# A fused attention and FFN layer: roots on GpSimd, copies shared between VectorE and ScalarE, and one PSUM pool of seven banks

**Profile.** The page is one execution under the profiler, slowest core; times in us unless marked ns, Lnnn a source line. Parts: engine busy times, 40 slices in busy tenths (PEclk is TensorE's granted clock), DMA queues, the critical chain, the costliest instruction groups (busy, mean ns, idle before and its releaser), DMA issues.

```text
span 414.4 us, 10576 instructions
## 1 busy us (share of the span) xinstructions
PE 348.2 (84%) x4430; PEld 177.9 (43%) x4430; DVE 311.5 (75%) x811; ACT 279.5 (67%) x248; POOL 9.7 (2%) x34
## 2 busy tenths in 40 slices
PE   0439948999989998989989999999999999966093
PEld 0324532544534543545434445544444543445062
DVE  4898889769899989886985575899793077287934
ACT  1018707989977796786997777888898999820030
POOL 7100000000000000000000000000000000000000
PEclk9999976999999998999999999999999999996556
DMA  7000000000000000000000000000000001000001
GB/s 201 10 0 2 3 1 0 4 2 2 2 2 0 2 3 0 2 4 0 3 2 0 2 2 2 2 2 2 2 0 3 2 2 28 3 2 25 0 2 51
DMA packets 6677, 3.89 MB, mean 9 GB/s; under 512 B 1062, under 2 KB 6502, under 8 KB 6630
## 3 DMA queue, kind: packets, MB, share of 16 engines
q1 hardware_dynamic: 5766, 2.73, 2.4%
q10 hardware_dynamic: 864, 0.49, 0.4%
HBM read 2.17 MB, written 1.05 MB: 8 GB/s over the span
## 4 chain that ended last, share of the span: by engine, by line
PE 47%; DVE 38%; issue 9%; ACT 3%; DMA 1%; DVEq 1%; ACTq 0%
PE o_acc L943 20%; PE scores L906 8%; ACT probs L855 3%; PE scratch L982 3%; PE scratch L1034 3%; PE scratch L1012 2%; DVE q_tmp L1106 2%; DVE q_tmp L1104 2%; DVE q_tmp L1098 2%; PE scratch L1049 2%; DVE qs L1090 2%; PE scratch L1000 2%; DVE o_sb L1272 1%; DVE q_tmp L1100 1%; PE scores L911 1%
## 5 line engine op out<-in xcount | busy, mean ns | idle before, releaser
L855 ACT ACTIVATE probs<-scores 128x1536 f32<-128x1536 f32 (+1 forms) x231 | 272.1, 1237 | 110.6 <-PE scores L906 41.9
L943 PE MATMUL o_acc<-probs,Vg 128*32 128x256 f32 (+1 forms) x2304 | 153.1, 380 | 1.3 <-ACT probs L855 0.8
L906 PE MATMUL scores<-QT_global,KT_g 32*128 32x512 f16 (+3 forms) x640 | 84.2, 362 | 5.1 <-ACT probs L855 4.3
L943 PEld LDWEIGHTS o_acc<-probs,Vg 128*32 128x32 f32 x2304 | 59.1, 110 | 57.5 <-issue 30.4
L906 PEld LDWEIGHTS scores<-QT_global,KT_g 32*128 32x128 f16 x640 | 20.8, 92 | 67.0 <-issue 33.2
L1034 PE MATMUL scratch<-wguT,xqT 128*128 128x352 f32 x64 | 24.3, 487 | 3.0 <-DVE h L1400 2.1
L1272 DVE STREAM_TRANSPOSE o_sb<-o_acc 128x512 f32<-128x512 f32 x16 | 11.4, 714 | 18.7 <-PE o_acc L943 18.4
L921 PE MATMUL scores<-eye,causal 32*128 32x128 f16 x256 | 18.1, 222 | 0.0
L1000 PE MATMUL scratch<-ident,k_wide_global 128*128 128x128 f16 x64 | 6.4, 266 | 13.8 <-DVE q_stack_global L1220 10.8
L1000 PE MATMUL scratch<-ident,k_wide_local 128*128 128x128 f16 x64 | 6.1, 243 | 11.5 <-DVE q_stack_local L1220 10.5
L1034 PEld LDWEIGHTS scratch<-wguT,xqT 128*128 128x128 f32 x64 | 10.2, 188 | 11.4 <-DVE h L1400 3.8
(11 more groups left out here) (160 smaller groups left out, 433.6 us busy)
## 6 DMA issues: line engine op xcount, KB each, us to landing
x_sb<-in_L_attn_hidden SPq DMA_DIRECT2D x4, 256.0 KB, 4.1
out<-x_sb SPq DMA_DIRECT2D x4, 256.0 KB, 2.3
rope_sb<-rope_tables ACTq DMA_DIRECT2D x1, 256.0 KB, 3.9
hq<-in_L_ffn_w_gate SPq DMA_DIRECT2D x1, 176.0 KB
hq<-in_L_ffn_w_up SPq DMA_DIRECT2D x1, 176.0 KB
wd_raw<-in_L_ffn_w_down SPq DMA_DIRECT2D x1, 176.0 KB, 5.2
l_wq_raw<-in_L_attn_l_wq ACTq DMA_DIRECT2D x1, 64.0 KB, 3.7
g_wq_raw<-in_L_attn_g_wq SPq DMA_DIRECT2D x1, 64.0 KB, 3.4
```

The source lines that it names most:

```text
L855: nc.scalar.activation(probs[:, u["slot"]:u["slot"] + nb, 0:wide], scores[:, u["bank"]:u["bank"] + nb, 0:wide], ACT.Exp, scale=EXP_SCALE). ...
L906: mm = nc.tensor.matmul(scores[:, u["bank"] + i, p.col:p.col + size], KT["global"][rows, p.g, 0, p.k0:p.k0 + P], qt[:, p.lo:p.hi], start=j ...
L943: mm = nc.tensor.matmul(o_acc[RQ * i:RQ * (i + 1), lo:hi], v, probs[:, plan.slot_of[RG * n + i], at:at + hi - lo], start=q.first and part ...
```

**Timings so far.**

| engine | busy us | share | instructions |
|---|---|---|---|
| TensorE (PE) matmul | 348.2 | 84% | 4430 |
| VectorE (DVE) | 311.5 | 75% | 811 |
| ScalarE (ACT) | 279.5 | 67% | 248 |
| GpSimd (POOL) | 9.7 | 2% | 34 |

**Reference program.**

```python
xn = _layernorm(x)
# attention branch
a = xn + global_latent_attn(rmsnorm(xn, norm1_w), ...)   # causal over all 2048 tokens
a = a + local_gqa_attn(rmsnorm(a, norm2_w), ...)         # each query sees the last 32 tokens
# both: q, k = rope(q, k); q, k = qk_norm(q), qk_norm(k); softmax(q k / sqrt(8)) v; @ wo
# FFN branch, every linear with blockwise fp4 quantisation (blocks of 16) of both operands
f = fp4_linear(silu(fp4_linear(xn, w_gate)) * fp4_linear(xn, w_up), w_down)
out = x + a + f
...
def qk_norm(x):
    return x * jax.lax.rsqrt(jnp.mean(x * x, axis=-1, keepdims=True) + EPS)
```

**Patch.**

- Every reciprocal square root becomes one GpSimd power with exponent -0.5, ordered by the planner.
- Copies out of PSUM, the squares ahead of a root, some products with one factor per row, and the copies that make the stacked q and k may run on either VectorE or ScalarE. The planner gives them to ScalarE when no exponential is due before they end and VectorE has other work or is busy.
- The seven banks form one pool. A unit takes the longest free run of up to three banks, and starts only with at least two; other products take one free bank, from the ends first.
- The residual sum of x, the FFN and the first attention is made ahead of the last output projection, which then adds into it.
- Local attention of chunks 1 to 3 (before: 2 and 3) waits until all global attention has been chosen; the planner's ranks and window for the FFN are changed.

```diff
-SETS = (3, 2)
-SCRATCH = 7 - sum(SETS)
+BANKS = 7
+UNIT, LEAST = 3, 2
...
-LATE_LOCAL = NC - 2
+LATE_LOCAL = NC - 3
...
-PATIENCE = 0.7
+PATIENCE = 0.3
+HELP_LATE, HELP_BUSY = -0.3, 0.3
+POW_FIXED, POW_EACH, POOL_CONSTANTS = 0.4, 0.01, 9.0
...
-FFN_FROM, FFN_TO = 60.0, 260.0
-QK_RANK, PV_RANK = 1.25, 1.4
-BLOCK_PACE, KEYS_LEAD = 0.45, 30.0
+FFN_FROM, FFN_TO = 20.0, 360.0
+QK_RANK, PV_RANK = 1.25, 1.8
+BLOCK_PACE, KEYS_LEAD = 0.5, 40.0
...
+    def free_run(self, t):
+
+        best = (0, 0)
+        for lo in range(BANKS):
+            n = 0
+            while n < UNIT and lo + n < BANKS and self.bank_free[lo + n] <= t:
+                n += 1
+            if n > best[1]:
+                best = (lo, n)
+        return best
+
+    def free_bank(self, t):
+
+        free = [b for b in range(BANKS) if self.bank_free[b] <= t]
+        return min(free, key=lambda b: (min(b, BANKS - 1 - b) if b < BANKS - 1 else -1, -b)) if free else None
...
     def make_unit(self, t):
         n = len(self.units)
-        room = SETS[n % 2]
+        bank, room = self.free_run(t)
...
-                and (n < 2 or (len(self.exp_end) > n - 2 and self.exp_end[n - 2] <= t))):
+                and (n < 2 or (len(self.exp_end) > n - 2 and self.exp_end[n - 2] <= t))
+                and self.free_run(t)[1] >= min(LEAST, RG * len(self.quads) - self.next_block)):
...
+    def help_step(self, t, wanted):
...
+            mine = self.reader.get(item) == "ACT"
+            step = steps(item)[op]
+            others += 2 if mine else step[0] is not None and self.step_ready(item, op, "DVE") <= t
+            if self.reader.get(item, "ACT") == "ACT" and len(step) == 3 and self.step_ready(item, op, "ACT") <= t and t + step[2] <= wanted + HELP_LATE:
+                found.append((self.pressing(name, item, "ACT"), name, item, op))
+        if not found or (others < 2 and self.free["DVE"] <= t + HELP_BUSY):
+            return False
...
+                return nc.gpsimd.tensor_tensor(small[k][1][:, 0:n], small[k][0][:, 0:n], minus_half[:, 0:n], ALU.pow)
...
             def scores_of(u):
-                n = u["n"]
-                if n >= 2:
-                    pe.wait_ge(exp_done, n - 1)
+                for user in u["before"]:
+                    if user[0] == "exp":
+                        pe.wait_ge(exp_done, user[1] + 1)
+                    else:
+                        for signal, count in seen.item(*user):
+                            pe.wait_ge(signal, count)
...
-                if kind == "final":
-                    c = item[1]
-                    dve.wait_ge(dve_done, max(made("wo", "local", c), made("down", tiles_of(c)[-1] // 2)))
-                    return v.tensor_tensor(x_sb[:, chunk(c), :], x1[:, chunk(c), :], x_sb[:, chunk(c), :], ALU.add)
+                    for signal, count in seen.item("sum", c):
+                        dve.wait_ge(signal, count)
+                    return v.tensor_tensor(x_sb[:, chunk(c), :], x_sb[:, chunk(c), :], b, ALU.add)
+                if kind == "sum":
```

More of the change, by code:

```diff
@@ L186, in make_chains @@
     post = [x for c in range(NC) for x in (("wo_turn", "local", c), ("wo", "local", c))]
-    final = [("final", c) for c in range(NC)]
+    final = [("sum", c) for c in range(NC)]
     ffn = [x for m in range(3) for x in (("quant_w", m), ("turn_w", m))] + ffn_before(0) + ffn_gates(0)
@@ L233, in four, with act, by_tile, power @@
     return 0.2 + n / 3840
+def act(n):
+    return 0.18 + n / 1200
+def by_tile(n):
+    return n * (act(P) + 0.09)
 def chained(times):
     return [(t, (i - 1,) if i else ()) for i, t in enumerate(times)]
-def dve_ops(item):
+SQUARES, REDUCE, ROOT, ADD = 0, 2, 4, 7
+Q_NORMED, K_NORMED, K_HIGH, Q_HIGH, K_LOW, K_WIDE, Q_LOW, Q_TWICE = range(8, 16)
+def power(n):
+    return POW_FIXED + POW_EACH * n
+def rope_steps(nt):
+    n = nt * (QC + KC)
+    small, q, k = 0.16 + n / 8 / 960, n * 4 // 5, n // 5
+    made = [(one(n), (), act(n)), (one(n), ()), (one(n), (SQUARES,)), (small, (REDUCE,)),
+            (None, (3,), None, power(n // 8)), (one(n // 2), ()), (one(n // 2), ()), (one(n), (1, 5, 6))]
+    return made + [(one(q), (ADD, ROOT)), (one(k), (ADD, ROOT)), (two(k), (K_NORMED,), act(k)),
+                   (two(q), (Q_NORMED,), act(q)), (one(k), (K_HIGH,)), (four(8 * 2 * k), (K_HIGH, K_LOW), act(8 * 2 * k)),
+                   (one(q), (Q_HIGH,)), (four(2 * q), (Q_HIGH, Q_LOW), act(2 * q))]
+def steps(item):
     kind = item[0]
@@ L244, in dve_ops @@
         n = SIZES[item[2]]
+        small = 0.17
         ops = [(0.29, ()) for _ in range(n)] + [(0.18, (i,)) for i in range(n)]
-        ops += [(0.17, tuple(range(n, 2 * n)))] * 2 + [(0.17, (2 * n, 2 * n + 1))]
-        ops += [(0.17, (2 * n + 1 + i,)) for i in range(1, RSQRT)]
-        return ops + [(0.36, (2 * n + 1 + RSQRT,)) for _ in range(n)]
+        ops += [(small, tuple(range(n, 2 * n)))] * 3 + [(None, (2 * n, 2 * n + 1), None, power(2 * n))]
+        ops += [(one(P * n), (2 * n + 2,), by_tile(n))]
+        return ops + [(one(P * n), (2 * n + 3, 2 * n + 4), by_tile(n))]
     if kind == "norm":
-        n = tokens(item[2])
-        return chained([one(n), one(n)] + [0.17] * (1 + RSQRT) + [one(n)])
+        n = SIZES[item[2]]
+        wide = one(P * n)
+        return [(wide, (), act(P * n)), (wide, (0,)), (0.17, (1,)), (None, (2,), None, power(n)), (wide, (3,), by_tile(n))]
     if kind == "xn":
-        return [(0.36, ())] * SIZES[item[1]]
+        n = SIZES[item[1]]
+        return [(one(P * n), (), by_tile(n))]
     if kind == "rope":
[L255 to L262, removed]
+        return rope_steps(SIZES[item[2]])
     if kind == "q_turn":
@@ L265, in dve_ops @@
     if kind == "k_turn":
-        return ([(0.18, ())] if item[1] == "local" and item[2] else []) + [(two(2 * tokens(item[2])), ())]
+        n = 2 * tokens(item[2])
+        return ([(0.18, ())] if item[1] == "local" and item[2] else []) + [(two(n), (), act(n))]
     if kind == "turn_x":
         n = tokens(item[2])
-        return [(0.18, ()), (one(n), (0,))] if item[1] == "local" and item[2] else [(one(n), ())]
+        return [(0.18, ()), (one(n), (0,), act(n))] if item[1] == "local" and item[2] else [(one(n), (), act(n))]
     if kind == "proj":
@@ L302, in __init__ @@
         self.free = {e: 0.0 for e in self.order}
+        self.free["POOL"] = 4.5
         self.units, self.next_block = [], 0
@@ L308, in __init__ @@
         self.slot_of, self.head_of_ring = {}, 0
-        self.bank, self.before_on_bank, self.bank_user, self.bank_free = {}, {}, [None] * SCRATCH, [0.0] * SCRATCH
+        self.bank, self.before_on_bank = {}, {}
+        self.bank_user, self.bank_free = [None] * BANKS, [0.0] * BANKS
         self.tanh_queue = []
         self.last_mode = None
-        self.ffn_total = sum(len(dve_ops(x)) for x in self.chains["ffn"])
+        self.reader = {}
+        self.ffn_total = sum(len(steps(x)) for x in self.chains["ffn"])
         self.ffn_made = 0
@@ L416, in dve_ready @@
                 t = max(t, self.seen("DVE", ("wo_turn", k, c - 1)))
-        elif kind == "wo" and item[1] == "global":
-            t = max(t, self.seen("DVE", ("xn", item[2])))
+        elif kind == "wo":
+            t = max(t, self.seen("DVE", ("xn", item[2]) if item[1] == "global" else ("sum", item[2])))
         elif kind in ("w_q", "w_local"):
@@ L424, in dve_ready @@
             t = self.seen("DVE", ("xn", chunk_of(XT * (item[1] + 1) - 1)))
-        elif kind == "final":
-            t = max(self.seen("DVE", ("wo", "local", item[1])), self.seen("DVE", ("down", tiles_of(item[1])[-1] // 2)))
-        ends = [self.op_done[item, i] for i in dve_ops(item)[op][1]]
+        elif kind == "sum":
+            t = max(self.seen("DVE", ("wo", "global", item[1])), self.seen("DVE", ("down", tiles_of(item[1])[-1] // 2)))
+        elif kind == "proj" and engine == "ACT" and item[2]:
+            t = max(t, self.seen("DVE", ("rope", item[1], item[2] - 1)))
+        ends = [self.op_done[item, i] for i in steps(item)[op][1]]
         return max([t] + ends)
@@ L596, in act_step @@
             self.exp_end.append(end + ACT_SEEN)
+            for i in range(len(u["blocks"])):
+                self.bank_free[u["bank"] + i] = end + ACT_SEEN
             self.times.append(end + ACT_SEEN)
@@ L600, in act_step @@
         return True
+    def help_step(self, t, wanted):
+        found, others = [], 0
+        for name in self.chains:
+            item, op = self.dve_next(name)
+            if item is None:
+                continue
+            mine = self.reader.get(item) == "ACT"
[5 more added lines that the diff above has]
+            return False
+        _, name, item, op = min(found, key=lambda x: x[0])
+        self.order["ACT"].append((item, op))
+        self.free["ACT"] = t + steps(item)[op][2]
+        self.step_made(name, item, op, self.free["ACT"] + ACT_SEEN)
+        if pe_parts(item):
+            self.reader[item] = "ACT"
+        return True
@@ new lines, in pool_step @@
```

(209 more changed lines are left out.)

463 lines of the change are left out of this document (248 added, 215 removed).

**Effect.** Change in run time: +16.3%.

The changed kernel took 486.6 us (486.03 to 488.03, four runs) against 418.58 us of the kernel before on the same chip: ratio 1.1633, 95% interval 1.1565 to 1.17. It is 68 us slower. The profiled execution has a span of 485.2 us.

A forecast was written before the change was run, and what follows sets the result against it. The prediction took TensorE to bound the middle and one chain of VectorE steps to set both ends. From 419 us it took 8 for units, 10 for the ends and 2 for gaps: 399, predicted as 400 us, range 389 to 412.

The forecast's parts named there:

- a GpSimd power of estimated 1 us: Roots of the norm and last rope: this power and two handovers replace about 2.4 us, gaining 1 to 2 us each.
- The ends: Start and end, set by one chain of VectorE steps: GpSimd roots, ScalarE's help and an earlier last sum gain 5 us each.
- The middle: Stretch bounded by TensorE, busy 59.49 of 60 us from 300 to 360 us, with ScalarE close behind at 56.30.
- The units: Score matmuls: three blocks whenever three banks are free leaves about 210 units of 231, saving about 8 us of TensorE.
- gaps: Small TensorE gaps, closed by VectorE's relief, ScalarE's copies and the FFN spread to 360 us: perhaps 2 us.
- VectorE's relief: VectorE loses some 35 us of root steps, which helps close small TensorE gaps, perhaps 2 us.
- The other side: Planned ScalarE copies delay exponentials, GpSimd powers of several us sit in chains: near 421 us; slower by over 1% 0.07.

**Why the prediction was wrong.**

The forecast was 400 us with a range of 389 to 412; the kernel took 486.6 us, 16% slower than before. The main cause: one GpSimd power over 128 partitions x 80 elements takes 13.1 to 13.8 us, and eight of them stand in chains that VectorE, and TensorE and ScalarE behind it, wait for: VectorE stood 88.4 us for them. With the power replaced by a product and every engine's order left as it was, the kernel took 384.7 us, so the powers' length is worth 102 us.

- **The step that failed: "a GpSimd power of estimated 1 us".** It was worked out from no row. The trace before has no power, and the number is near the cost that the planner itself assumes (0.4 + 0.01 x 80 = 1.2 us). The trace after shows 1.01 to 1.28 us for 128x4, 1.64 to 2.61 for 128x8 and 13.13 to 13.84 for 128x80. From the last of either size that is (13.14 - 1.01) / 76 = 0.16 us for each element of a row, 16 times the planner's. The 11 VectorE steps that it replaces took 0.20 to 0.24 us each, 2.6 us together. With that length the root became a wait of 10 to 12 us in all eight ropes, where the forecast had a gain of 1 to 2 us at the two ends and no term at all for a root in the middle.
- **The ends.** Five us were to be gained at either end. The first exponential came at 40.08 instead of 29.46 us, and the stage from the last local attention on took 51.2 instead of 47.5 us. With products in place of the powers these were 28.23 and 40.4 us. The gain at the end was then real (7.1 us), but that at the start only 1.2 us. The root of the first rope gave 2.4 us there, where 1 to 2 were counted. The norm ahead of it gave nothing: the step ahead of the rope's root came at 18.68 us, before at 18.46, though the norm's root had taken 2.3 us on VectorE (6.87 to 9.21; the rows that the forecast names for it show only a rope). Behind the root the way to the first exponential was 0.9 us longer. On it the copy that spreads the keys had gone from VectorE (first line, before) to ScalarE (second line, with the products):

```profile
25.70 0.69 DVE L1218 COPY k_wide_global<-k_stack_global 128x2048 f16<-128x2048 f16 x1
22.91 1.90 ACT L1119 COPY k_wide_global<-k_stack_global 128x2048 f16<-128x2048 f16 x1 [0.36 <-DVE k_stack_global L1528]
```

- **The middle.** There the powers cost most, 77.5 us, though other work was at hand. VectorE's order is fixed when the kernel is built. It put the product that needs a root about where a power of 1.2 us would have ended: with products of 0.35 to 1.03 us in the same order VectorE waited at most 0.2 us in all, with the powers 10 to 12 us each time. TensorE and ScalarE ran out of work behind it. With nothing changed but the planner's cost of a power, the kernel took 426.1 us: 60 of the 102 us were the order (one run), and some 41 stay with an order made for long powers, 24 of them at the two ends, where little or no other work is ready for TensorE.
- **The units.** Forecast: about 210 units for 231, 8 us of TensorE. There were 200, and the score matmuls took 74.7 us with the products in place (84.2 before), 9.5 us less. This term was right. The whole middle was 21.0 us shorter there, against 10 us counted for units and gaps together: TensorE was busy 13.7 us less and idle 7.3 us less, where 2 us were counted for gaps. Which part of the change gave the surplus was not separated.
- **VectorE's relief.** Forecast were 35 us of root steps, and in the trace before these steps take 35.1 us. VectorE's busy time fell by 44 us (311.5 to 267.3): more work left it, and ScalarE's busy time rose by 12 us. The count was right, and worth nothing while VectorE waits for GpSimd.
- **The other side.** It was named that powers of several us could sit in the chains, but the time given for it, 421 us, was worked out from delayed exponentials alone, and a loss was given 7%. The other half of that sentence, copies on ScalarE that delay exponentials, made no net loss: with the same copies in the same places and products for the roots the kernel took 384.7 us.
- **Without the mistake** the sum would still have been off. With products, which took at most about the 1 us that was assumed for a power, the kernel took 384.7 us, below the range: the middle gained 21.0 us where 10 were counted, the ends 8.4 where 10 were. With the ropes' roots back on VectorE, and the planner told the true cost of the other powers, it took 401.3 us against 416.6 before. That this is next to 400 is in part luck: cut in the same way, its start came 0.5 us later than before, its middle was 9.5 us shorter and its end 6.0.

**What to carry to other kernels.**

Before an operation moves to an engine that has never run it in your traces, time that operation alone, at its full width; the number that the kernel's own planner assumes is no measurement. In a kernel with fixed orders a slow operation with a wrong cost is paid for twice, once as latency and once as the order laid out for it: here 41 and 60 us. To mend the order alone was not enough: at 426.1 us (one run) the kernel was still slower than before (416.6). A stretch where one engine is busy and all others are idle names such a chain at a glance.

**What the runs showed of the hardware.**

At one and the same size the operation decides GpSimd's time. In the same instruction, with the same operands and shape, a product of 128x80 took 0.35 to 1.03 us (eight of them, 0.51 us in the mean) and a power 13.1 to 13.8 us. VectorE's steps with two inputs on 128x80 took 0.24 us, so the product was in the mean about twice as slow on GpSimd, and the power some 55 times. The Trainium skill (GPSIMD Engine Reference, section "Engine selection") gives about twice VectorE's time for elementwise operations with two inputs, such as a product; the trace agrees in the mean.

The waits also slowed the matmuls themselves. The same 4430 matmuls in the same order were busy 348.7 us with the powers and 335.0 us with the products, at mean granted clocks of 0.871 and 0.948. In the 13.2 us of the last power TensorE did nothing, and the granted clock averaged 0.57 there, near the lower of its two levels (1.2 of 2.4 GHz). In the first power TensorE did nothing for 13.9 us either, and the rows show 1.00 there; no run was made to find out why.
